# Mixture-of-experts chain on one core: the last 256 tokens of the last layer computed densely, scatters and loads reordered

## The diff under test

The last group (two tiles, 256 tokens) no longer goes through the table: the table holds 1,792 tokens, so 28 scatters and 35 tiles are left instead of 32 and 39. For these 256 tokens all eight experts are computed and weighted with the gate, which is zero for experts not taken: four experts between the end of the layer before and the first tile, four behind the last tile, summed in SBUF (`acc_b`) and stored by ScalarE at the end. The first 16 scatters wait for one further activation of the layer before each; the last 12 wait only for their group's indices. SyncE issues the first eight weight loads ahead of the row loads, then the row loads of the first 16 pairs, then the bias stores. The merge is issued by SyncE alone, in four parts, and GpSimd adds in place of VectorE; `part(k, rows)` is the k-th quarter of the rows, cut to the 64 partitions that hold routed tokens where the quarter contains the last group. `done(t)` counts the products of a step, `halves(t)` its halves.

```diff
@@ -179,10 +179,20 @@
 TS = 128
 STATIC = EF
-DYN = NT * KF // TS - 1
+BI, BN = GROUPS[-1]
+BCOLS = slice(BI * P, (BI + BN) * P)
+BW = BN * P
+N_A = NT - BW
+DYN = N_A * KF // TS - 1
 NTAU = STATIC + DYN
 NPAIR = (NTAU + 1) // 2
-RANKS = NT
+EB = 4
+Q_B = BI // 4
+assert Q_B >= 2 and BN == 2
+STEPS = NPAIR + EF - EB
+RANKS = N_A
 M1 = RANKS // TS - 1
 N_PIECE = RANKS // P
...
@@ -625,6 +654,16 @@
         def first_at(t, f, a):
             return bank(2 + 2 * (t % 2) + f // 2)[:, 2 * TS * (f % 2) + TS * a:2 * TS * (f % 2) + TS * a + TS]
+        def first_of_both(t, f):
+            return bank(2 + 2 * (t % 2) + f // 2)[:, 2 * TS * (f % 2):2 * TS * (f % 2) + 2 * TS]
+        def hidden_b(e, f):
+            return bank(4 + 2 * (e % 2) + f // 2)[:, BW * (f % 2):BW * (f % 2) + BW]
+        def result_b(e, a):
+            return bank(e // 2)[:, BW * (e % 2) + P * a:BW * (e % 2) + P * a + P]
         def out_at(a):
             return bank(6 + a)[:, 0:P]
...
@@ -743,8 +782,15 @@
                              ).then_inc(s_w1d[j % W1], 16)
                 sp.dma_start(b1d[:, j % W1, :], cols[:, bass.ds(e * FC + R_BF, FC)]).then_inc(s_w1d[j % W1], 16)
-            sp.wait_ge(s_disp, 16 * (4 * K0 + TILES * KF))
+            sp.wait_ge(s_tab, 4)
+            expert_of = multi(tab[0:1, 1, 0:W1], mybir.EngineType.SP, EF - 1)
+            for j in range(W1):
+                weights(j)
+            sp.wait_ge(s_disp, 16 * (4 * K0 + N_A // P * KF))
             for t in range(STATIC // 2):
+                load(t)
+            first_of = multi(tab[0:1, 0, 0:DYN], mybir.EngineType.SP, (RANKS - TS) * S1 + EF)
+            for t in range(STATIC // 2, XR):
                 load(t)
             for k in range(4):
@@ -752,20 +798,25 @@
                 for s in range(2):
                     sp.dma_start(out2_v[s, :, 4 * k:4 * k + 4, :],
                                  obias[64 * s:64 * s + 64, 4 * k:4 * k + 4, :]).then_inc(s_base2, 16)
-            sp.wait_ge(s_tab, 4)
-            expert_of = multi(tab[0:1, 1, 0:W1], mybir.EngineType.SP, EF - 1)
-            for j in range(W1):
-                weights(j)
-            first_of = multi(tab[0:1, 0, 0:DYN], mybir.EngineType.SP, (RANKS - TS) * S1 + EF)
-            for t in range(STATIC // 2, NPAIR):
+            for t in range(XR, NPAIR):
                 load(t)
             expert_of += multi(tab[0:1, 1, W1:DYN], mybir.EngineType.SP, EF - 1)
             for j in range(W1, DYN):
                 weights(j)
             added(sp, NTAU - 2)
-            sp.dma_start(o2[:], out2.rearrange("(p r) d -> p r d", r=TILES)).then_inc(s_o2, 16)
-            merge(sp, (0, 2))
-            sp.wait_ge(s_fin, 64)
+            for k in range(4):
+                rows2, parts = part(k, out2)
+                sp.dma_start(o2[parts, 4 * k:4 * k + 4, :], rows2).then_inc(s_o2, 16)
+            added(sp, NTAU - 1)
+            for k in range(4):
+                rows1, parts = part(k, out_rows)
+                sp.dma_start(o1[parts, 4 * k:4 * k + 4, :], rows1).then_inc(s_yst[k], 16)
+            for k in range(4):
+                sp.wait_ge(s_sum, k + 1)
+                rows1, parts = part(k, out_rows)
+                sp.dma_start(rows1, o1[parts, 4 * k:4 * k + 4, :]).then_inc(s_fin, 16)
+            sp.wait_ge(s_fin, 16 * 4 + 16 * 2)
         @block.gpsimd
...
@@ -903,15 +954,15 @@
                 ).then_inc(s_disp, 16)
             pool.wait_ge(s_fill, 16 * N_PIECE)
-            for g in range(NG):
+            for g in range(NG - 1):
                 pool.wait_ge(s_idx, 1 + g + 1)
                 pool.wait_ge(s_ctk, g + 1)
                 pool.wait_ge(s_row, g + 1)
                 for i in range(GROUPS[g][0], GROUPS[g][0] + GROUPS[g][1]):
-                    if g < len(PLACE_AT):
-                        pool.wait_ge(s_hid, PLACE_AT[g] + 2 + i - GROUPS[g][0])
                     for k in range(KF):
+                        if g < 2:
+                            pool.wait_ge(s_hid, PLACE_AT[0] + 2 + 8 * g + KF * (i - GROUPS[g][0]) + k)
                         scatter(g, i, k)
             for h in range(NTAU):
...
@@ -932,6 +983,13 @@
                     compute_op=ALU.add).then_inc(s_sa[h % 2], 16)
             added(pool, NTAU - 1)
             added(pool, NTAU - 2)
+            pool.wait_ge(s_o2, 16 * 4)
+            for k in range(4):
+                pool.wait_ge(s_yst[k], stores0[k] + 16)
+                parts = part(k, out_rows)[1]
+                G.tensor_tensor(o1[parts, 4 * k:4 * k + 4, :], o1[parts, 4 * k:4 * k + 4, :],
+                                o2[parts, 4 * k:4 * k + 4, :], ALU.add).then_inc(s_sum, 1)
         @block.scalar
         def _(act):
...
@@ -1085,11 +1143,21 @@
                                      ACT.Copy).then_inc(s_gcT, 1)
                     if n in ROUTE_AT:
                         tokens_out(ROUTE_AT.index(n))
-            tokens_out(NG - 1)
-            act.wait_ge(s_row, NG)
-            A.activation(gat[:], stage[:, :, D + 1:ROW], ACT.Exp).then_inc(s_gexp, 1)
+            for e in range(EB):
+                if e >= 3:
+                    act.wait_ge(s_bo, 2 * (e - 3) + 2)
+                for f in range(FC):
+                    if f % 2 == 0:
+                        act.wait_ge(s_bf, 2 * e + f // 2 + 1)
+                    op = A.activation(hid1[:, e % 3, f, :], hidden_b(e, f), ACT.Relu,
+                                      bias=cols[:, R_BF + e * FC + f:R_BF + e * FC + f + 1])
+                op.then_inc(s_brl, 1)
+                if e == EB - 2:
...
@@ -1105,12 +1173,15 @@
...
-            for t in range(NPAIR):
+            for t in range(STEPS):
                 for f in range(FC):
                     if f % 2 == 0:
                         act.wait_ge(s_m1, NT0 + 2 * t + f // 2 + 1)
                     if t >= 3 and f == 0:
-                        act.wait_ge(s_m2, 2 * (t - 3) + 2)
+                        act.wait_ge(s_m2, done(t - 3))
+                    if t >= NPAIR:
+                        k = R_BF + expert_b(t) * FC + f
...
                         op.then_inc((s_ra, s_rb)[f // 2], 1)
                     if f == 1 and t + 2 < NPAIR:
                         exps(t + 2)
-            merge(act, (1, 3))
+            act.wait_ge(s_yev, done(STEPS - 1))
+            act.wait_ge(s_base[Q_B % 2], 64)
+            for s in range(2):
+                act.dma_start(out_v[s, :, BI:BI + BN, :], acc_b[64 * s:64 * s + 64, :, :]).then_inc(s_fin, 16)
...
+            def gates_turned():
                 dve.wait_ge(s_gatp, 1)
                 V.tensor_copy(gatT[:], ps[:, 2, 128:256]).then_inc(s_gatT, 1)
+            def sum_b(e):
+                dve.wait_ge(s_bo, 2 * (e | 1) + 2)
+                for a in range(BN):
+                    if e:
+                        dve.wait_ge(s_bacc, 2 * (e - 1) + a + 1)
+                    else:
+                        dve.wait_ge(s_gat, 1)
+                    V.scalar_tensor_tensor(acc_b[:, a, :], result_b(e, a), gat[:, BI + a, e:e + 1],
+                                           acc_b[:, a, :] if e else xtok[:, Q_B % 2, BI % 4 + a, :],
+                                           ALU.mult, ALU.add).then_inc(s_bacc, 1)
             for u in range(NU):
...
@@ -1633,13 +1723,17 @@
                         route1_places(PLACE_AT.index(n))
                     if n in TOP_AT:
                         route1_top(TOP_AT.index(n))
-            route1_places(NG - 2)
             evac(NU - 1)
             own_add(NU - 1)
+            route1_places(NG - 2)
+            tables()
             route1_top(NG - 1)
-            route1_places(NG - 1)
             gates_of_tokens()
-            tables()
+            sum_b(0)
+            sum_b(1)
+            gates_turned()
+            sum_b(2)
+            sum_b(3)
             dve.wait_ge(s_tab, 4)
             _, expert_of = nc.values_load_multi_w_load_instructions(
...
             for t in range(2):
                 x_rows(t)
-            for t in range(NPAIR + 2):
-                if t >= 2:
+            for t in range(STEPS + 2):
+                if t == 2:
+                    dve.wait_ge(s_ob, Q_B + 1)
+                    dve.wait_ge(s_bacc, 2 * EB)
+                    V.tensor_tensor(acc_b[:], acc_b[:], obias[:, BI:BI + BN, :], ALU.add).then_inc(s_bacc, 1)
+                if t - 2 >= NPAIR:
+                    for a in range(BN):
+                        dve.wait_ge(s_m2, done(t - 2, a))
+                        dve.wait_ge(s_bacc, 2 * EB + 1)
+                        if t - 3 >= NPAIR:
+                            dve.wait_ge(s_yev, done(t - 3, a))
+                        e = expert_b(t - 2)
+                        V.scalar_tensor_tensor(acc_b[:, a, :], out_at(a), gat[:, BI + a, e:e + 1], acc_b[:, a, :],
+                                               ALU.mult, ALU.add).then_inc(s_yev, 1)
+                elif t >= 2:
                     for a, h in two(t - 2):
                         dve.wait_ge(s_m2, h + 1)
                         if h >= 6:
...
```

(87 more changed lines are left out.)

## The program it belongs to

```python
logits = x_flat @ gate_w.T
topk_probs, topk_idx = jax.lax.top_k(jax.nn.softmax(logits), 2)
hidden = relu(einsum('th,ehf->tef', x_flat, w1) + b1)      # 8 experts, h=128, f=512
all_out = einsum('tef,efh->teh', hidden, w2) + b2
y_flat = sum(take_along_axis(all_out, topk_idx[:, :, None], 1) * topk_probs[:, :, None], 1)
return x + y_flat
```

## Baseline

| what | value |
|---|---|
| median of 3 runs | 446.46 us (445.76 to 449.81) |
| profiled execution | 444.99 us, span 443.3 us |
| TensorE busy | 358.7 us, 81% of the span |
| GpSimd busy | 244.8 us, 55% |
| VectorE, ScalarE busy | 233.8 us (53%), 206.7 us (47%) |
| the last layer's stretch of the span | about 275 to 443.3 us |

### Its profile

The page is one execution under the profiler, slowest core; times in us unless marked ns, Lnnn a source line. Parts: engine busy times, 40 slices in busy tenths (PEclk is TensorE's granted clock), DMA queues, the critical chain, the costliest instruction groups (busy, mean ns, idle before and its releaser), DMA issues.

```text
span 443.3 us, 7175 instructions
## 1 busy us (share of the span) xinstructions
PE 358.7 (81%) x2070; PEld 276.9 (62%) x2070; DVE 233.8 (53%) x713; ACT 206.7 (47%) x523; POOL 244.8 (55%) x274
## 2 busy tenths in 40 slices
PE   8997978999999589989999896865180999998400
PEld 7994343444699576856757775852070999998300
DVE  1679978645487332645668699775020344433202
ACT  2333151986466337837564974533050465545100
POOL 7188708778877735767700101777420556667760
PEclk9998699999999979999999999886685799999955
DMA  4690243964565437867501294111365678862326
GB/s 115 174 260 24 71 174 109 321 212 147 160 169 163 118 89 268 303 204 240 151 0 25 51 306 108 52 57 51 98 170 149 135 145 223 181 159 24 33 75 216
DMA packets 61516, 63.49 MB, mean 143 GB/s; under 512 B 12517, under 2 KB 48550, under 8 KB 60582
## 3 DMA queue, kind: packets, MB, share of 16 engines
q1 hardware_dynamic: 48406, 40.77, 31.3%
q0 software_dynamic: 9904, 11.04, 13.1%
q10 hardware_dynamic: 3168, 11.22, 6.5%
HBM read 32.05 MB, written 23.22 MB: 125 GB/s over the span
## 4 chain that ended last, share of the span: by engine, by line
PE 51%; DVE 14%; DMA 13%; issue 9%; POOL 7%; SPq 5%; ACT 1%; DVEq 0%; POOLq 0%; ACTq 0%
PE ps L1825 6%; PE ps L1836 6%; PE ps L1953 5%; DMA out_d<-ysb,xrow_a 5%; PE ps L2095 4%; PE ps L1698 4%; PE ps L1699 4%; PE ps L1700 4%; PE ps L2081 4%; POOL disp L900 2%; PE ps L1797 1%; SPq L753 1%; POOL xr_b L870 1%; PE ps L1795 1%; DVE hid_lo L1495 1%
## 5 line engine op out<-in xcount | busy, mean ns | idle before, releaser
L1059 ACT ACTIVATE hid<-ps,cols 128x512 f32<-128x512 f32 (+3 forms) x84 | 51.7, 619 | 38.2 <-PE ps L1953 19.9
L883 POOL DMA_INDIRECT ygat<-yd,idxy x36 | 37.7, 1047 | 22.5 <-ACT hid L1059 16.0
L900 POOL DMA_INDIRECT disp<-stage,idx x32 | 31.9, 996 | 30.9 <-DVE idx L1569 22.0
L1122 ACT ACTIVATE hid<-ps,b1d 128x128 f32<-128x128 f32 x124 | 35.2, 381 | 26.7 <-PE ps L2081 26.7
L928 POOL DMA_INDIRECT out_dram<-ysb,xrow_a x16 | 24.8, 1552 | 40.0 <-DVE ysb L1678 32.6
L2095 PE MATMUL ps<-wf,hid 128*128 (+1 forms) x312 | 41.4, 285 | 3.7 <-DVE ysb L1678 2.8
L1698 PE MATMUL ps<-in_hi,wc 128*128 128x512 f32 (+3 forms) x84 | 41.9, 499 | 2.1 <-DVE in_lo L1424 2.1
L2095 PEld LDWEIGHTS ps<-wf,hid 128*128 128x128 f32 x312 | 38.5, 199 | 5.0 <-issue 5.0
L870 POOL DMA_INDIRECT xr_a<-hd,invx x24 | 27.8, 1159 | 20.3 <-DVE invx L1301 13.3
L968 ACT ACTIVATE hid<-ps,cols 128x512 f32<-128x512 f32 x35 | 23.9, 686 | 31.4 <-PE ps L1825 16.3
L1825 PE MATMUL ps<-h_f,raw 128*128 128x512 f32 x70 | 38.5, 637 | 0.0
(11 more groups left out here) (308 smaller groups left out, 837.7 us busy)
## 6 DMA issues: line engine op xcount, KB each, us to landing
disp<-empty ACTq DMA_DIRECT2D x16, 616.5 KB
w1d<-wf SPq DMA_DIRECT2D x31, 256.0 KB, 2.5
g0a<-gt_d SPq DMA_DIRECT2D x6, 1280.0 KB, 8.9
yd<-yr SPq DMA_DIRECT2D x33, 128.0 KB, 1.9
wf<-in_L_ffn_w_dram SPq DMA_DIRECT2D x1, 2048.0 KB, 8.7
wf<-in_L_ffn_w_dram SPq DMA_DIRECT2D x8, 256.0 KB, 7.1
raw<-in_L_ffn_We_dram SPq DMA_DIRECT2D x2, 960.0 KB, 7.2
xrow_a<-disp SPq DMA_DIRECT2D x24, 68.5 KB, 2.0
```

The costliest lines, as they stand in the source:

```text
L900: G.indirect_dma_start(out=disp, out_offset=bass.IndirectOffsetOnAxis(ap=idx[:, i, k:k + 1].bitcast(U32), axis=0), in_=stage[:, i, :], in_ ...
L1059: A.activation(hid[:, n % 4, lo:hi], src, ACT.Gelu_apprx_tanh, bias=bias).then_inc(s_hid, 1)
```

## A guess before measuring

It took GpSimd's scatters, SyncE's queue and the chained scatter-adds, not arithmetic, as the bound. The last scatter-add 20 us earlier, less about 2 us of longer tail, saves 18 us: 428 us, 420 to 436 in 8 of 10 cases.

## Measured

Change in run time: -2.4%.

The changed kernel takes 438.37 us (median of 10 runs) against 450.68 us for the kernel before, measured beside it (10 runs): ratio 0.9757, 95% interval 0.9711 to 0.9803. The profiled execution of the changed kernel took 435.95 us, with a span of 434.1 us.

A forecast was written before the change was run, and what follows sets the result against it.

The forecast's parts named there:

- 18 us were forecast: Whole kernel: last scatter-add 20 us earlier, tail about 2 us longer, net 18 us saved.
- The second scatter-add: GpSimd's second scatter-add: waits for the bias stores, now behind 24 row loads, and starts near 339.5 us.
- its own start of 313 us: SyncE's queue: weights out by about 313 us; then 1.9, about 2.7, 13.5, 6.3 and 2.5 us are added.
- the last scatter landed: End of GpSimd's scatters: with 28 left, the last lands near 312 us.
- The pace of the scatter-adds: GpSimd after the second scatter-add: 33 more at 2.07 us bring the last to about 408 us.
- the late pairs: Scatter-adds late in the old kernel's stretch: about 2.1 us each, waiting for the one two before to land.
- The end: Merge: tail grows by about 2 us; one queue issues its transfers, GpSimd adds at 0.63 us an addition.
- The first product: TensorE's first product, after earlier weights and row loads: starts near 315 us instead of 319.84.
- 5.84: Landing of the last scatter-add: 5.84 us; if every one took that, the kernel would end near 470 us.

## Looking back

### Why the prediction was wrong in size

The forecast was 428 us, 0.959 of the 446.46 us first measured; the kernel measured 438.37 us beside 450.68 us, a ratio of 0.9757. The direction held, the size did not: 18 us were forecast, and the profiles, counted from the first scatter, show 12.9.

**The main cause of the gain.** The 256 tokens that are computed densely take four tiles out of two serial chains of indirect transfers on GpSimd: the scatters that send the rows to the table, and the scatter-adds that add each tile's result to an accumulator. With SyncE's old order put back into the changed kernel, the third scatter-add still came 5.1 us earlier than before, counted from the first scatter (four scatters at 1.28 us), and from there to the last one it took 71.8 us for 32 intervals where the kernel before takes 81.6 us for 36: 14.9 us in all, for the change without its new order. The kernel before with the new order alone ran at 1.0014 of its time (0.994 to 1.0089). That the scatter-adds and not the products set the pace is in the trace of the changed kernel: from the second on, VectorE began each tile's result 8.6 to 12.1 us ahead of its scatter-add. The dense products lie beside this chain: TensorE runs their first half from 301.0 to 315.9 us, under the scatters (the last lands at 317.76), and their second from 400.4 to 415.2, ahead of the landing of the last scatter-add (418.37).

**The second scatter-add, right in its cause, and by luck so close.** The forecast added up SyncE's queue (row loads 13.5 us, bias stores 6.3 us, and the rest) and put the second scatter-add at 339.5 us, 64.5 us behind the first scatter; measured 64.7. Its terms add up to 339.9 from its own start of 313 us. Two misses cancelled: the last scatter landed 39.1 us behind the first and not 38, and the stores took 5.33 us to issue and not 6.3. It waits for the bias stores, which the new order puts behind 24 row loads. With these stores moved ahead of the row loads it came at 55.7 us, and the kernel took 428.02 us. So the earlier rows and weights bought a gap's end and the later bias stores sold it again: before, GpSimd idled 13.80 us behind its second scatter-add, now it idles 8.75 us ahead of it.

**The pace of the scatter-adds, slightly off.** The step was 33 further ones at 2.07 us. Measured, they took 70.85 us, 2.15 us each: the late pairs, which the forecast had gone by, were quicker than the average of the stretch. That is 2.5 us. From the third scatter-add to 385.13 us, about as long as SyncE still issued weight loads, the pace was 2.22 us, from there to the last 2.08; no run took the loads out, so that they are the reason is not shown. Each scatter-add waits for the one two before it to land. The Trainium skill, in "DMA: Bandwidth & Descriptors", Rules for kernel authors, says why the program can't drop that wait: an accumulating transfer reads its destination and writes it later, so another's write to the same bytes in between is lost. No run here left the wait out.

**The end, the step that failed.** The step was: the tail grows by about 2 us, since one queue issues its transfers and GpSimd adds at half of VectorE's speed. The half was right: 1.23 us an addition (4.91 us for four) against 0.63. The Trainium skill, in "GPSIMD Engine Reference", Engine selection, has about twice for two-input elementwise work, and the trace agrees. But the stretch from the landing of the last scatter-add to the end went from 9.5 to 15.7 us, 6.3 more. What was left out is GpSimd's closing drain, a term that the forecast put at nothing. Before, it ran from 434.0 to 440.3 us, under the loads and additions of the merge, and cost nothing; in the changed kernel the additions go ahead of it, they end at about 428.1 us (423.18 + 4.91), and the drain keeps the program until 433.9 us, 3.3 us after SyncE was through. With the additions back on VectorE the same stretch took 10.2 us and the kernel 429.58 us. So 5.5 of the 6.3 us are the additions' place on GpSimd, drain and slower additions together, and 0.7 us are left for everything else in the new merge, the single queue among it.

**The first product, late, and without a price here.** It was put near 315 us; counted from the first scatter it was forecast at 40.0 us and TensorE began its first row tile at 44.0. The tile was there at 319.99 us, and 2.69 us more show as TensorE's issue. The bias products behind the dense half ended at 319.3 us and ScalarE's copies of them at 319.95; what follows in the program ahead of the first tile is the reading of the expert numbers into registers. That this reading fills the 2.69 us is inferred from that order; no run took it out. The second scatter-add waited for the bias stores anyway, and its result was complete 10.8 us ahead of it, so this moved nothing in the changed kernel.

The misses add up: 0.2 us at the second scatter-add, 2.5 for the pace, 4.2 at the end (15.7 against 11.5), less 1.7 us because the last scatter-add landed after 4.15 us and not 5.84. That is 5.2 us, within rounding the distance between the forecast's 150.1 us from first scatter to end (64.5 + 68.3 + 5.84 + 11.5) and the measured 155.4.

That is about half of the 10.4 us between 428 and 438.37 us. Of the rest, 3.7 us lie ahead of the first scatter, which started at 274.96 us in the profile before and at 278.67 in that of the changed kernel, but at 275.01 with only the bias stores moved; about 1 us is that the profiled execution lies 2.4 us below the median now and lay 1.5 us below it before; what is left is rounding in the forecast. No run shows a cause for the first two.

### What to carry to other kernels

When rows or weights are moved forward in an issuing queue, look at what they are moved in front of: here eight stores with one consumer, on the chain that sets the end, lost what the loads had won. Where a chain of transfers that wait for each other sets the end, work that takes links out of it can pay even if it computes eight experts for tokens that need two. Before work is put at the end of GpSimd's program, read when its closing drain ran: here it was hidden only as long as GpSimd had nothing more to do. Moving the bias stores and taking the additions back to VectorE each paid by itself; no run did both.

### What the hardware showed that was not expected

- GpSimd's drain at the end of the program took 6.28 us before (434.0 to 440.3) and 5.79 us with the additions on VectorE (417.1 to 422.9), while SyncE's took 7 ns and ScalarE's 0.15 to 0.40 us. Behind GpSimd's own additions it ended 5.8 us after the last of them. What makes GpSimd's so long no run here shows.
- The trace named VectorE's gated result for a wait of 8.75 us in the changed kernel, and the landing of the bias stores for the same wait in two others (11.96 us with the new order alone, 8.64 us with the additions on VectorE). The result that it named had been complete for 10.8 us when the scatter-add started, and moving the stores settled it.
- The first scatter started at 274.96 us in the kernel before and at 283.81 with the new order alone, and at 278.67, 280.06, 275.01 and 278.36 us in the changed kernel and its three variants, though the code ahead of it is all but the same. A difference of a few us between two spans may lie there. Counted from that scatter, two kernels that differ only behind the last scatter-add, the changed one and the one with the additions on VectorE, agree within 1.3 us at the second scatter-add and 1.0 us at the last.
